# Turning and adding a network's output inside the next attention, and behind the first products of the last network

## The edit

In the middle, the transposes of a network's output go from the end of the joined stage into the next attention, behind its third score tile (TURN_OUT = 2), in bank 3, which the preparation uses later. The addition goes to the head of VectorE's next preparation, ahead of keep. The wait of the value products for the addition is dropped, since bank 4 is no longer used for it. At the end, the last network's first two blocks go ahead of the turning and addition of the network before (OUT_BLOCK = 1), and the copy of x1 into x_keep, with its wait for the store, goes behind block 6 (KEEP_BLOCK). The scaled output y_t gets the place of h_t.

```diff
--- before.py
+++ after.py
@@ -62,7 +62,7 @@
 NPAIR = 2
 QL = 16
 NL = S // QL
-TAIL_BANK, OUT_BANK = 6, 4
+TAIL_BANK, OUT_BANK = 6, 3
 MAX_BANK = (TAIL_BANK, 3)
 UNIT = 8
 NU = KB * NG // UNIT
@@ -171,7 +171,7 @@
         gated = spare[:, 6 * S:9 * S].rearrange("p (a q) -> p a q", a=NGATED)
         silu_g = spare[:, 9 * S:11 * S].rearrange("p (a q) -> p a q", a=2)
         inner = spare[:, 11 * S:14 * S].rearrange("p (a q) -> p a q", a=NINNER)
-        y_t = spare[:, 14 * S:15 * S]
+        y_t = h_t[:]
         combine_t = sb("combine_t", [E, S])
         h2_hi, h2_lo = sb("h2_hi", [P, S], F32R), sb("h2_lo", [P, S], F32R)
         mod_post = sb("mod_post", [P, 5])
@@ -302,6 +302,8 @@
         ACT_AT = dict(comb=5, attn=8, h2=20, route=23)
         DVE_AT = dict(comb=2, hand=2, residual=11, norm=16, route=(25, 28, 31, 34, 37, 40))
         TURN_C = 58
+        TURN_OUT = 2
+        OUT_BLOCK, KEEP_BLOCK = 1, 6
 
 
 
@@ -1023,14 +1025,16 @@
                         gate_block(b - 1, n)
                     steps(3 * k + 2)
                 split(b, feed)
-                if feed:
-                    add_output(b - 1)
                 if count != OUT_LINKS:
                     raise ValueError(f"OUT_LINKS is {count}")
 
             def feed_last(f):
                 for n in range(BLK + 1):
                     gate_block(f, n)
+                    if n == OUT_BLOCK:
+                        add_output(f - 1)
+                    if n == KEEP_BLOCK:
+                        keep(f)
                 add_output(f)
 
             prepare(0, first=True)
@@ -1045,13 +1049,15 @@
             prepare(1)
             after_attend(0, False, True)
             for t in range(1, B - 1):
+                if t > 1:
+                    add_output(t - 2)
                 keep(t - 1)
                 prepare(t + 1, route_of=t - 1)
                 after_attend(t, True, True)
+            add_output(B - 3)
             keep(B - 2)
             route(B - 2)
             after_attend(B - 1, True, False)
-            keep(B - 1)
             feed_last(B - 1)
 
 
@@ -1181,15 +1187,12 @@
                                      start=False, stop=(j == QG - 2), skip_group_check=True)
                 last.then_inc(scores_b, 1)
 
-            def values(b, u, quarters, fed):
+            def values(b, u, quarters):
 
                 half, kb = u // KB, u % KB
                 if u == 0 and 0 in quarters:
                     pe.wait_ge(handed_over, ONE + b + 1)
                     pe.nop(nofuse=True)
-                    if fed is not None:
-                        pe.wait_ge(x2_done, ONE + fed)
-                        pe.nop(nofuse=True)
                 pe.wait_ge(exps, ONE + KB * NG * b + UNIT * (u + 1))
                 for c in quarters:
                     for j in range(4):
@@ -1215,7 +1218,9 @@
                         pe.nop(nofuse=True)
                     full_scores(b, n)
                     if n >= UNIT and n % UNIT in VALUES:
-                        values(b, n // UNIT - 1, VALUES[n % UNIT], fed)
+                        values(b, n // UNIT - 1, VALUES[n % UNIT])
+                    if b > 1 and n == TURN_OUT:
+                        turn_output(b - 2)
                     if prepare_next and n == TURN_H:
                         turn_h(b + 1)
                     if prepare_next and n == MM_Q:
@@ -1233,7 +1238,7 @@
                             pe.wait_ge(linear_halves, ONE + 2 * (b + 2))
                             pe.nop(nofuse=True)
                         turn_combine(b - 1, 3)
-                values(b, NU - 1, range(4), fed)
+                values(b, NU - 1, range(4))
 
 
             def two_part_product(dst, w_hi, w_lo):
@@ -1340,16 +1345,14 @@
                     down_block(b - 1, BLK)
                 if not maxima_next:
                     turn_combine(b, TAIL_BANK)
-                if feed:
-                    turn_output(b - 1)
                 pe.wait_ge(h2_split, b + 1)
 
             def feed_last(f):
-                pe.wait_ge(x2_done, ONE + f)
-                pe.nop(nofuse=True)
                 for n in range(BLK + 1):
                     gate_block(f, n)
                     up_block(f, n)
+                    if n == OUT_BLOCK:
+                        turn_output(f - 1)
                     if n >= 2:
                         down_block(f, n - 2)
                 down_block(f, BLK - 1)
```

## What the kernel has to compute

```python
x = x + ga * attention(layernorm(x) * (1 + ca) + sa)
h = layernorm(x) * (1 + cb) + sb
combine = weights of the 8 chosen experts of each token        # [tokens, 32], else zero
g = silu(einsum('th,eih->tei', h, w_gate))
u = einsum('th,eih->tei', h, w_up)
routed = einsum('tei,ehi->th', g * u * combine[:, :, None], w_down)
shared = (silu(h @ sh_gate.T) * (h @ sh_up.T)) @ sh_down.T
x = x + gb * (routed + shared)
```

## The kernel as it stood

| what | value |
|---|---|
| measured time, median of three | 1134.23 us |
| profiled execution, its own time | 1143.47 us |
| its span in the trace | 1141.7 us |
| granted TensorE clock, mean | 0.929 of full speed |
| TensorE matmul busy | 1024.5 us (90%) |
| VectorE busy | 694.7 us (61%) |
| ScalarE busy | 481.6 us (42%) |
| GpSimd busy | 339.1 us (30%) |
| weighing of a block on GpSimd (L529) | 1282 ns, 128 times |
| load of spread rows, issue to landing | 3.2 us, 256 issues of 128 KB |

### One profiled run, no edit

How to read it: one execution, slowest core, us unless ns; L and a number is a source line. 1 busy time by engine, 2 the same in 40 slices (tenths; PEclk the granted TensorE clock), 3 DMA queues, 4 the chain that set the end, 5 groups by cost and what they waited for, 6 DMA issues and landing times. The chain is left out here.

```text
span 1141.7 us, 34185 instructions
## 1 busy us (share of the span) xinstructions
PE 1024.5 (90%) x14962; PEld 682.9 (60%) x14962; DVE 694.7 (61%) x1282; ACT 481.6 (42%) x788; POOL 339.1 (30%) x233
## 2 busy tenths in 40 slices
PE   4657978899999989999999989999999989999968
PEld 2216743676567745776557845776557755676645
DVE  4891659564867388564876388564876478503622
ACT  2104720564237612574237612573227622474312
POOL 4410600061324333061324223161323323102534
PEclk9557985899999999998999989998999989999989
DMA  5951431044512443044511444043511454003232
GB/s 119 274 156 28 150 97 53 13 150 122 159 40 66 143 136 107 22 150 122 153 45 51 138 142 122 21 150 110 149 51 46 144 139 134 12 3 86 75 98 70
DMA packets 89187, 115.51 MB, mean 101 GB/s; under 512 B 22320, under 2 KB 67504, under 8 KB 84528
## 3 DMA queue, kind: packets, MB, share of 16 engines
q1 hardware_dynamic: 89040, 113.33, 34.3%
HBM read 78.04 MB, written 35.26 MB: 99 GB/s over the span
## 5 line engine op out<-in xcount | busy, mean ns | idle before, releaser
L627 ACT ACTIVATE probs<-ps 128x512 f32<-128x512 f32 x512 | 291.6, 602 | 159.9 <-PE ps L1180 107.2
L859 DVE TENSOR_REDUCE col_max<-ps 128x2 bf16<-128x1024 f32 x256 | 302.8, 1227 | 67.8 <-PE ps L1152 66.7
L529 POOL TENSOR_TENSOR probs<-probs,spread 128x512 f32<-128x512 f32 x128 | 164.1, 1282 | 462.5 <-DVE probs L876 445.1
L1180 PE MATMUL ps<-qrel,rel 128*128 128x32 bf16 x5120 | 210.3, 194 | 0.0
L645 ACT ACTIVATE probs<-ps 128x512 f32<-128x512 f32 x136 | 81.4, 598 | 303.9 <-PE ps L1243 303.7
L1180 PEld LDWEIGHTS ps<-qrel,rel 128*128 128x128 bf16 x5120 | 180.7, 101 | 0.0
L1264 PE MATMUL ps<-probs,wd 128*128 128x512 f32 x272 | 142.1, 611 | 0.0
L1173 PE MATMUL ps<-qst,kst 128*128 128x64 bf16 x2560 | 129.9, 194 | 12.1 <-DMA qst<-max_rows_by_slot 6.9
L1196 PE MATMUL ps<-probs,v_ones 128*32 128x256 f32 x2048 | 133.8, 384 | 0.0
L1133 PE MATMUL ps<-k_pc,content_op 64*128 64x384 bf16 (+2 forms) x512 | 83.0, 343 | 53.7 <-DVE col_max L859 36.5
L876 DVE TENSOR_TENSOR probs<-ps,probs 128x512 f32<-128x512 f32 x136 | 93.1, 685 | 52.4 <-PE ps L1243 40.1
(11 more groups left out here) (156 smaller groups left out, 1202.1 us busy)
## 6 DMA issues: line engine op xcount, KB each, us to landing
spread<-combine_rows SPq DMA_DIRECT2D x256, 128.0 KB, 3.2
qrel<-q_rows SPq DMA_DIRECT2D x32, 384.0 KB
qst<-q_rows SPq DMA_DIRECT2D x16, 384.0 KB
kst<-k_rows SPq DMA_DIRECT2D x16, 384.0 KB
kst_far<-k_rows SPq DMA_DIRECT2D x16, 384.0 KB
q_rows<-q_pc SPq DMA_DIRECT2D x8, 384.0 KB, 2.8
k_rows<-k_pc SPq DMA_DIRECT2D x8, 384.0 KB, 2.5
q_rows<-q_even SPq DMA_DIRECT2D x8, 384.0 KB, 3.3
```

The lines of the kernel that those rows point to most:

```text
L529: pool.tensor_tensor(inner[:, n % NINNER, :], gated[:, n % NGATED, :], spread[:, n % NSPREAD, :], ALU.mult).then_inc(inner_done, 1)
L627: act.activation(probs[:, u % 2, :, q0:q0 + QG], bank[n % NT].rearrange("p (h q) -> p h q", q=QG), ACT.Exp, scale=SCORE_SCALE).then_inc(ex ...
L859: dve.tensor_reduce(col_max[:, u // (NL // 2), :, u % (NL // 2)], ps[:, pair:pair + 2, :], AX_X, ALU.max).then_inc(group_maxima, 1)
L1180: last = pe.matmul(by_query[:, :, j:j + 2], rel[:, t0:t0 + P], qrel[:, :, q0:q0 + 2], start=False, stop=(j == QG - 2), skip_group_check=True)
```

## Expected

The prediction took TensorE to bound the kernel where the change acts, waiting for the scaled output at eight turnings. It summed 5.6 us for six boundaries and 7 us for the last network to 12.6 us, so 1121.6 us, range 1117 to 1127.

## On the chip

Run time went down by 1.6%.

The changed kernel takes 1120.34 us (median of four runs, 1116.19 to 1122.84); the kernel before took 1134.53 us beside it (four runs). The ratio is 0.9837 with a 95% interval of 0.9801 to 0.9873, so the fall is 1.6%, against 1.1% in the sum that was forecast; the two medians alone differ by 14.2 us and give 0.9875.

The account below looks back on a forecast made before the run.

Parts of the forecast that it names:

- Six boundaries at 0.93 us: Six turnings between a network and the next attention: scores begin 0.93 us earlier, held by the split of h2; 5.6 us.
- turning of the output hidden behind a later wait: Next attention: four transposes (0.49 us) move behind the third score tile, where TensorE waits 0.57 us anyway; counted as hidden.
- The last network, 7 us: Last network: VectorE's 8.84 us store wait leaves the path, spread rows then bind; 6 to 7.5 us, say 7.
- the earlier first products: Last network: first gates start earlier by 0.9 us or so, added within its 6 to 7.5 us.
- The way to the other side: Six attentions: later addition, store and copy delay the next preparation 2 us or more, TensorE waits; about 1141 us; slower 0.02.

## Looking back

### Why the prediction was right in its direction and too small

The measured cause first. The kernel became faster because TensorE lost the waits that the change took away, and also because it ran less of the time at the lower clock, which the forecast did not count. The change is worth 1.6% (ratio 0.9837, 0.9801 to 0.9873). In the two profiled executions the span fell by 20.7 us: 5.2 us are waits of TensorE taken away at six boundaries (a full cycle, from one network's end to the next, without any stretch at the lower clock fell from 127.10 to 126.24 us, five times, and the shorter last one from 103.88 to 103.03), 6.15 us come from the last network, 7.9 us from TensorE being at 1.2 GHz for less of the time in the middle, and 1.4 us from the part ahead of everything that the change moved. The 7.9 us were in no term of the prediction. The two terms that it had come to 11.3 us, a little less than the 12.6 us forecast. The timed runs, of which three of four before the change took 1133 to 1135 us, differ by 14.2 us in the median, which leaves about 3 us for the clock and the start; none of those three left a trace.

1. *Six boundaries at 0.93 us, 5.6 us.* The sum let the next attention's scores begin 0.93 us earlier at each of six places, with the turning of the output hidden behind a later wait. Right: 5.2 us, 0.86 us each. As forecast, the split of h2 (the network's normalised input, cut into two parts) and no longer the scaled output holds the first scores, and the four transposes hide where TensorE waits for the exponentials anyway (0.33 us of that wait are still left behind them).

2. *The last network, 7 us, of which about 0.9 us for the earlier first products.* The mechanism was right and the size nearly: 6.15 us. VectorE's wait of 8.84 us for a store, with TensorE's stall of 7.29 us behind it, is gone, and the landing of the spread rows (the chosen experts' weights of each token, loaded for GpSimd) binds next, 3.74 us after their first issue where the sum took 3.2. With nothing changed but the place of the copy into x_keep, the end took 45.6 us instead of 53.2 in one execution, as much as with the whole new order while the clock stayed up (45.4 us, also one execution). So the earlier first products gave 0.3 us there and not 0.9: they run into the same wait. In two of three executions of the whole new order, the profiled one among them, TensorE ran some 4 us at a mean clock of 0.58 to 0.63 behind that wait, and the end took 47.1 us.

3. *The step that failed: the sum was made at one clock.* It priced each boundary by what the row loses there and took the rest of the cycle as fixed. But before the change nearly every joined stage (the end of an attention together with a network) had a stretch at 1.2 GHz, worth 1.6 to 2.6 us a cycle, and whether it came was not fixed by the code: the same code gave full cycles of 127.10, 128.7 and 129.5 us in one execution. Nine of twelve executions of the kernel before, run again, took 1139 to 1142 us and three 1133 to 1135. With the middle of the change alone the kernel took 1123.7 us (ratio 0.9875, 0.984 to 0.991), some 14 us less, though its waits are worth 5 to 6.

4. *What brings the clock back is the length of the cycle, not the removed wait.* With the old boundary in place, but 0.84 us of value products left out of each attention, all five full cycles of the profiled execution were clean, that is at full clock throughout, at 126.24 to 126.26 us, and the median time was 1123.4 us (ratio 0.9854, 0.9824 to 0.9885), where the work left out alone would give 1134.4. With the whole change in place and 0.72 us of repeated products in a cycle, four of five cycles had the lower clock again and the time was 1131.1 us, where the added work alone would give 1124.6 to 1125.4. A clean cycle of 126.83 us, tried with the old boundary, still had four slow cycles beside one clean one. The Trainium skill, page "TensorE: Matmul & The Clock Gate", section "Part 1: The HAM clock gate", says that the monitor behind the clock runs freely and does not start anew with a kernel. That the same cycle is clean at one time and slow at another agrees with it; the monitor itself is in no row here. Over the nine executions with a profile and a known clean length, 13 of 15 full cycles were clean where that length is 126.24 to 126.26 us, and 6 of 30 where it is 126.83 to 127.10. The short length does not make a cycle safe: with the change, three full cycles were clean and the next two took 127.78 and 128.67 us. Why a cycle that is 126.24 us long when clean is slow so much more seldom than one of 127 us stays open; only lengths from 126.24 to 127.10 us were tried, and no run shows that a still shorter cycle would do better.

5. *The way to the other side.* The strongest rival of the forecast was that the addition, its store and the copy come later, so that the next preparation slips by 2 us or more and TensorE waits for it. This did not come. The addition starts 3.77 us after the start of the last step of the split of h2 instead of 1.97, and the next norm 9.00 us after it instead of 7.94, a slip of about 1.1 us, but no new wait of TensorE for the preparation appears: its waits for queries and normalised rows stand at one each in the whole span, as before.

6. *The starting time.* The forecast of 1121.6 us counted from 1134 us. Over 11 to 23 runs at a time the kernel before had a median near 1140 us. That the changed kernel's 1120.34 us comes so near to the forecast is luck: the start was drawn low and the gain was put low, and the two errors offset each other. The ratio to runs beside it, 0.9837, is below the forecast ratio of 0.989 and its interval does not hold that; from the 1134.23 us of the start this ratio gives 1115.7 us, below the forecast range of 1117 to 1127.

### What to carry to other kernels

When a loop repeats a stage with a light stretch of TensorE in it, compare the length of clean and slow cycles and their granted clock before pricing a saving: here 0.86 us taken off a cycle of 127 us gave back more in clock than in waits, and work added to a cycle took it away again. Such a gain hangs on the length of the cycle, so it can be lost with the next change (0.72 us of work added to each cycle cost 8 to 11 us in all), and a sum from rows should say what it would be at either level. At the end of a kernel, follow a wait on a store back to what it protects, and to what stands ahead of the store in its queue: in the one execution tried, moving one copy behind later work was worth the whole new order, and the store that it waited for had been issued 5.66 us after its data were ready, behind eight loads.

### What the runs showed of the hardware

The lower clock came or stayed away behind the same waits of TensorE (1.15 and 0.8 us), and a change of under 1 us in a cycle of 126 to 127 us moved most cycles from a clock of 0.97 or 0.99 to one of 1.00, or back; I had not expected so small a step to matter. Leaving out three of four value products of a quarter saved nothing (1.05 against 1.07 us), since the four run side by side. And the mean granted clock of a whole execution said little on its time (0.960 at 1141.62 us, 0.931 at 1139.28 us, of the same kernel); the clock by cycle did.
